# Linear attention: the logits of a tile's two sequences multiply in turn on the upper and the lower array rows

## The diff under test

The two sequences of a tile share one unit of work on PE. For each quarter `j`, the units 2j and 2j+1 are the two sequences: six matmuls of 64 rows each, three products by two sequences, in turn on partitions 0 to 63 and 64 to 127, into two banks. The rounded part fills `cs[:, 0, :]` and the rest `cs[:, 1, :]` (and `xs` alike), so each is made by one operation of 128 partitions in place of two of 64. The pairs are issued after transposes 1, 3, 5, 7 (keys) and 8, 10, 12, 14 (queries); before, units were issued after each of 1 to 14. Units are stored at `place(i)`, so that what follows finds them as before; the transposes of a tile now wait for all its units.

```diff
+        place = lambda i: KC * (i % 2) + i // 2
             def context_rest(t, u):
-                for b in range(2):
-                    dve.wait_ge(s["cs_hi"], t * 2 + b + 1)
-                    nc.vector.tensor_tensor(cs[other(b), b, :], cx[own(b), u, :], cs[own(b), b, :].bitcast(F32),
-                                            ALU.subtract).then_inc(s["cs_lo"], 1)
+                dve.wait_ge(s["cs_hi"], t + 1)
+                nc.vector.tensor_tensor(cs[:, 1, :], cx[:, u, :], cs[:, 0, :].bitcast(F32), ALU.subtract)\
+                    .then_inc(s["cs_lo"], 1)
...
             def context_rounded(t, u):
-                for b in range(2):
-                    nc.scalar.copy(cs[own(b), b, :], cx[own(b), u, :]).then_inc(s["cs_hi"], 1)
+                nc.scalar.copy(cs[:, 0, :], cx[:, u, :]).then_inc(s["cs_hi"], 1)
...
-            def key_logits(t, u, i):
-                if i == 0:
-                    pe.wait_ge(s["cs_lo"], t * 2 + 2)
-                if i < 3:
-                    pe.wait_ge(s["qsub"], at("qsub", t * UN - (0, 2, 1)[i]))
-                else:
-                    pe.wait_ge(s["kexp"], at("kexp", t * UN + i - 2))
-                for w, start in ((w_hi, True), (w_lo, False)):
-                    mm = nc.tensor.matmul(keys_ps(i)[:, :], w[:, 1, P * (i % KC):P * (i % KC) + P], cs[:, i // KC, :],
-                                          start=start, stop=not start)
-                mm.then_inc(s["lg"], 1)
+            PRODUCTS = ((w_hi, 0), (w_hi, 1), (w_lo, 0))
+            def key_logits(t, u, j):
+                if j == 0:
+                    pe.wait_ge(s["cs_lo"], t + 1)
+                for i in (2 * j, 2 * j + 1):
+                    if i < 3:
+                        pe.wait_ge(s["qsub"], at("qsub", t * UN - (0, 2, 1)[i]))
+                    else:
+                        pe.wait_ge(s["kexp"], at("kexp", t * UN + i - 2))
+                for n, (w, x) in enumerate(PRODUCTS):
+                    for b in range(2):
+                        mm = nc.tensor.matmul(keys_ps(2 * j + b)[:, :], w[own(b), 1, P * j:P * j + P], cs[own(b), x, :],
+                                              start=n == 0, stop=n == 2)
+                        if n == 2:
+                            mm.then_inc(s["lg"], 1)
...
+            def query_logits(t, u, j):
+                for i in (2 * j, 2 * j + 1):
+                    if i < 3:
+                        pe.wait_ge(s["kexp"], at("kexp", t * UN + UN - 2 + i))
+                    else:
+                        pe.wait_ge(s["qsub"], at("qsub", t * UN + i - 2))
...
             def pair(t, u):
-                    if i == 1:
-                        logits[0]()
-                        logits[1]()
-                    if 0 < i < 2 * UN - 1:
-                        logits[i + 1]()
+                    if i % 2 and i < UN:
+                        key_logits(t + 1, 1 - u, i // 2)
+                    elif i >= UN and i % 2 == 0:
+                        query_logits(t + 1, 1 - u, (i - UN) // 2)
```

More of the change, by code:

```diff
@@ L1668, in queries @@
                 pool.wait_ge(s["qrcp"], t * UN + i + 1)
-                heads = q[:, u, i, :].rearrange("p (h d) -> p h d", h=H0)
-                nc.gpsimd.tensor_tensor(heads, heads, qrcp[:, u, i, :].unsqueeze(2).to_broadcast([P, H0, DH0]), ALU.mult)\
+                heads = q[:, u, place(i), :].rearrange("p (h d) -> p h d", h=H0)
+                nc.gpsimd.tensor_tensor(heads, heads, qrcp[:, u, place(i), :].unsqueeze(2).to_broadcast([P, H0, DH0]), ALU.mult)\
                     .then_inc(s["q"], 1)
@@ L1713, in normed_rest @@
             def normed_rest(t):
-                for b in range(2):
-                    dve.wait_ge(s["xs_hi"], t * 2 + b + 1)
-                    nc.vector.tensor_tensor(xs[other(b), b, :], xln[own(b), :], xs[own(b), b, :].bitcast(F32),
-                                            ALU.subtract).then_inc(s["xs_lo"], 1)
+                dve.wait_ge(s["xs_hi"], t + 1)
+                nc.vector.tensor_tensor(xs[:, 1, :], xln[:, :], xs[:, 0, :].bitcast(F32), ALU.subtract)\
+                    .then_inc(s["xs_lo"], 1)
             def context_rest(t, u):
-                for b in range(2):
-                    dve.wait_ge(s["cs_hi"], t * 2 + b + 1)
-                    nc.vector.tensor_tensor(cs[other(b), b, :], cx[own(b), u, :], cs[own(b), b, :].bitcast(F32),
-                                            ALU.subtract).then_inc(s["cs_lo"], 1)
+                dve.wait_ge(s["cs_hi"], t + 1)
+                nc.vector.tensor_tensor(cs[:, 1, :], cx[:, u, :], cs[:, 0, :].bitcast(F32), ALU.subtract)\
+                    .then_inc(s["cs_lo"], 1)
             def key_max(t, u, i):
                 dve.wait_ge(s["lg"], at("lg", t * 2 * UN + i + 1))
-                nc.vector.reduce_max(kmax[:, u, i:i + 1], keys_ps(i)[:, :], AX.X, negate=True).then_inc(s["kmax"], 1)
+                nc.vector.reduce_max(kmax[:, u, place(i):place(i) + 1], keys_ps(i)[:, :], AX.X, negate=True)\
+                    .then_inc(s["kmax"], 1)
             def query_shift(t, u, i):
@@ L1731, in query_shift @@
                 heads = queries_ps(i)[:, :].rearrange("p (h d) -> p h d", h=H0)
-                nc.vector.reduce_max(qmax[:, u, i, :], heads, AX.X).then_inc(s["qmax"], 1)
+                nc.vector.reduce_max(qmax[:, u, place(i), :], heads, AX.X).then_inc(s["qmax"], 1)
                 dve.wait_ge(s["qmax"], t * UN + i + 1)
-                nc.vector.tensor_tensor(q[:, u, i, :].rearrange("p (h d) -> p h d", h=H0), heads,
-                                        qmax[:, u, i, :].unsqueeze(2).to_broadcast([P, H0, DH0]), ALU.subtract)\
+                nc.vector.tensor_tensor(q[:, u, place(i), :].rearrange("p (h d) -> p h d", h=H0), heads,
+                                        qmax[:, u, place(i), :].unsqueeze(2).to_broadcast([P, H0, DH0]), ALU.subtract)\
                     .then_inc(s["qsub"], 1)
@@ L1739, in query_sum @@
                 dve.wait_ge(s["qexp"], t * UN + i + 1)
-                nc.vector.reduce_sum(qsum[:, u, i, :], q[:, u, i, :].rearrange("p (h d) -> p h d", h=H0), AX.X)\
+                nc.vector.reduce_sum(qsum[:, u, place(i), :], q[:, u, place(i), :].rearrange("p (h d) -> p h d", h=H0), AX.X)\
                     .then_inc(s["qsum"], 1)
                 dve.wait_ge(s["qsum"], t * UN + i + 1)
-                nc.vector.reciprocal(qrcp[:, u, i, :], qsum[:, u, i, :]).then_inc(s["qrcp"], 1)
+                nc.vector.reciprocal(qrcp[:, u, place(i), :], qsum[:, u, place(i), :]).then_inc(s["qrcp"], 1)
             def mixing(t, u, b):
@@ L1856, in normed_rounded @@
                 act.wait_ge(s["lg"], at("lg", t * 2 * UN))
-                for b in range(2):
-                    nc.scalar.copy(xs[own(b), b, :], xln[own(b), :]).then_inc(s["xs_hi"], 1)
+                nc.scalar.copy(xs[:, 0, :], xln[:, :]).then_inc(s["xs_hi"], 1)
             def key_exp(t, u, i):
@@ L1862, in key_exp @@
                 act.wait_ge(s["kmax"], t * UN + i + 1)
-                nc.scalar.activation(k[:, u, i, :], keys_ps(i)[:, :], ACT.Exp, bias=kmax[:, u, i:i + 1],
-                                     accum_out=ksum[:, u, i:i + 1]).then_inc(s["kexp"], 1)
+                x = place(i)
+                nc.scalar.activation(k[:, u, x, :], keys_ps(i)[:, :], ACT.Exp, bias=kmax[:, u, x:x + 1],
+                                     accum_out=ksum[:, u, x:x + 1]).then_inc(s["kexp"], 1)
             def query_exp(t, u, i):
                 act.wait_ge(s["qsub"], at("qsub", t * UN + i + 1))
-                nc.scalar.activation(q[:, u, i, :], q[:, u, i, :], ACT.Exp).then_inc(s["qexp"], 1)
+                nc.scalar.activation(q[:, u, place(i), :], q[:, u, place(i), :], ACT.Exp).then_inc(s["qexp"], 1)
             def keys_out(t, i):
@@ new lines, in query_logits @@
+            def query_logits(t, u, j):
+                if j == 0:
+                    pe.wait_ge(s["xs_lo"], t + 1)
+                for i in (2 * j, 2 * j + 1):
[3 more added lines that the diff above has]
+                        pe.wait_ge(s["qsub"], at("qsub", t * UN + i - 2))
+                for n, (w, x) in enumerate(PRODUCTS):
+                    for b in range(2):
+                        mm = nc.tensor.matmul(queries_ps(2 * j + b)[:, :], xs[own(b), x, P * j:P * j + P], w[own(b), 0, :],
+                                              start=n == 0, stop=n == 2)
+                        if n == 2:
+                            mm.then_inc(s["lg"], 1)
@@ L1966, in transpose_keys @@
                 b, n = i // KC, i % KC
-                pe.wait_ge(s["kexp"], at("kexp", t * UN + KC * b + KC))
+                pe.wait_ge(s["kexp"], at("kexp", t * UN + UN))
                 for r in range(KC):
@@ L1979, in transpose_queries @@
                 b, n = i // KC, i % KC
-                pe.wait_ge(s["q"], t * UN + KC * b + KC)
+                pe.wait_ge(s["q"], t * UN + UN)
                 for r in range(KC):
@@ L2037, in A @@
             def A(t, u):
```

(6 more changed lines are left out.)

## The program it belongs to

```python
x = x + _L0_xattn_ref(_layernorm(x, axis=-1), ctx_4096, Wq, Wkv, Wout, b_out, g)   # x: (32, 64, 512)

def _L0_xattn_ref(x, context, Wq, Wkv, Wout, b_out, g):      # 8 heads of 64
    q = jnp.einsum('oc,bcn->bon', Wq, x)                     # 512 x 64 by 64 x 512
    kv = jnp.einsum('oc,bcn->bon', Wkv, context)
    k, v = jnp.split(kv, 2, axis=1)
    q = jax.nn.softmax(split_heads(q), axis=-2) * scale      # over the 64 of a head
    k = jax.nn.softmax(split_heads(k), axis=-1)              # over the positions
    ctx = jnp.einsum('bhdn,bhen->bhde', k, v)
    out = jnp.einsum('bhde,bhdn->bhen', ctx, q)
    ...                                                      # Wout, b_out, a norm over channels, g
```

## Baseline

| | us |
|---|---|
| median of 3 runs | 3833.03 (3830.14 to 3837.53) |
| profiled execution, span | 3835.5 |
| PE busy in the span | 3421.5 (89%) |
| DVE busy in the span | 2030.5 (53%) |
| ACT busy in the span | 1240.1 (32%) |
| first and last start of a key logits matmul | 459.1 and 1041.5 |
| PE, DVE, ACT, POOL busy in 600 to 700 | 94.25, 79.39, 61.47, 30.84 |
| granted PE clock in 600 to 700 | 1.00 |

### Profiler output for the unedited kernel

How to read it: one execution, slowest core, us unless ns; L and a number is a source line. 1 busy time by engine, 2 the same in 40 slices (tenths; PEclk the granted TensorE clock), 3 DMA queues, 4 the chain that set the end, 5 groups by cost and what they waited for, 6 DMA issues and landing times. The chain is left out here.

```text
span 3835.5 us, 51359 instructions
## 1 busy us (share of the span) xinstructions
PE 3421.5 (89%) x16992; PEld 2625.8 (68%) x16992; DVE 2030.5 (53%) x3313; ACT 1240.1 (32%) x2647; POOL 1025.9 (27%) x793
## 2 busy tenths in 40 slices
PE   5999789999967869999999999968699999999977
PEld 4888544444436558887888888756588888888744
DVE  6444488888736544455544554454544444444453
ACT  2222255555522112333332332311223333333311
POOL 1333123333310223133232323223422221222120
PEclk8999899999988979999999999989799999999966
DMA  4333400000001011111111111000211111111001
GB/s 139 98 97 95 133 12 16 11 11 16 11 6 66 36 42 33 43 36 46 36 30 44 36 46 31 19 9 3 61 36 55 46 36 54 46 45 45 14 15 44
DMA packets 168740, 162.92 MB, mean 42 GB/s; under 512 B 10576, under 2 KB 142288, under 8 KB 162144
## 3 DMA queue, kind: packets, MB, share of 16 engines
q1 hardware_dynamic: 168672, 162.07, 13.8%
HBM read 123.24 MB, written 38.80 MB: 42 GB/s over the span
## 5 line engine op out<-in xcount | busy, mean ns | idle before, releaser
L843 DVE TENSOR_TENSOR X<-X,at_ps_wo 128x512 f32<-128x512 f32 x256 | 175.8, 687 | 813.9 <-PE at_ps_wo L731 813.9
L731 PE MATMUL at_ps_wo<-at_wo_hi,at_ot_hi 128*128 128x512 f32 x1024 | 434.0, 424 | 82.7 <-DVE at_ot_lo L831 82.7
L675 PE MATMUL at_ps_q<-at_xt_hi,at_wq_hi 128*128 128x512 f32 x1024 | 426.9, 417 | 19.0 <-POOL at_wq_lo L633 19.0
L788 ACT CAST at_ot_hi<-at_ps_pv 128x512 fp32r<-128x512 f32 x256 | 150.1, 586 | 876.6 <-PE at_ps_pv L718 876.3
L675 PE MATMUL at_ps_q<-at_xt_lo,at_wq_hi 128*128 128x512 f32 x1024 | 405.0, 396 | 0.0
L675 PE MATMUL at_ps_q<-at_xt_hi,at_wq_lo 128*128 128x512 f32 x1024 | 404.5, 395 | 0.0
L731 PE MATMUL at_ps_wo<-at_wo_hi,at_ot_lo 128*128 128x512 f32 x1024 | 404.3, 395 | 0.0
L731 PE MATMUL at_ps_wo<-at_wo_lo,at_ot_hi 128*128 128x512 f32 x1024 | 403.4, 394 | 0.0
L653 POOL TENSOR_TENSOR at_prob<-at_prob,at_rc 128x1024 f32<-128x1024 f32 x64 | 121.9, 1904 | 878.0 <-DVE at_rc L871 878.0
L695 PE MATMUL at_ps_sc<-at_k,at_q 128*128 128x64 f32 x2048 | 353.6, 278 | 1.7 <-ACT at_q L776 1.7
L695 PEld LDWEIGHTS at_ps_sc<-at_k,at_q 128*128 128x128 f32 x2048 | 306.2, 193 | 21.0 <-ACT at_q L776 2.9
(11 more groups left out here) (274 smaller groups left out, 7022.3 us busy)
## 6 DMA issues: line engine op xcount, KB each, us to landing
at_v_raw<-v_scratch SPq DMA_DIRECT2D x256, 128.0 KB, 3.0
v_scratch<-kv_vsb SPq DMA_DIRECT2D x32, 512.0 KB, 3.6
kT_scratch<-kv_kts SPq DMA_DIRECT2D x32, 512.0 KB, 4.1
at_wq_raw<-wq_dram SPq DMA_DIRECT2D x16, 1024.0 KB, 5.0
at_k<-kT_scratch SPq DMA_DIRECT2D x64, 256.0 KB, 2.7
at_wo_raw<-wo_dram SPq DMA_DIRECT2D x16, 1024.0 KB, 5.4
kv_kts<-wkv_dram SPq DMA_DIRECT2D x4, 1024.0 KB, 5.8
kv_ct<-ctxT_dram SPq DMA_DIRECT2D x16, 256.0 KB, 4.4
```

The source lines that it names most:

```text
L675: mm = nc.tensor.matmul(q_ps[h % 2][:, :, :], w[:, r, h, :], x[:, r, 512 * (j % SLOTS):512 * (j % SLOTS) + 512], start=r == 0 and i == 0, ...
L731: mm = nc.tensor.matmul(wo_ps[:, :], x[:, t % 2, h, :], w[:, h, :], start=h == 0 and i == 0, stop=h == GROUP - 1 and i == 2)
L788: nc.scalar.copy(by_sequence(ot_hi, t), pv_of_tile).then_inc(s["othi"], 1)
L843: nc.vector.tensor_tensor(tile, tile, wo_ps[:, :], ALU.add).then_inc(s["xacc"], 1)
```

## Measured

Run time went up by 5.3%.

The changed kernel takes 4035.26 us (median of 4 runs, 4033.56 to 4038.11) against 3833.86 us: 201 us more, a ratio of 1.053 (95% interval 1.0516 to 1.0544). The profiled execution is 4033.6 us long. Nearly all of the difference is in this layer: its first and last key logits stood 582.4 us apart before (459.1 to 1041.5) and stand 781.5 us apart after (459.2 to 1240.7), 199 us more.

What follows compares the result with a forecast made beforehand. No engine was taken to bound the whole 38.6 us tile: PE paces the key half, DVE the query half, a chain between. Terms -0.9 - 0.5 + 0.7 = -0.7 us a tile, 16 tiles, -11 us: 3822 us, range 3800 to 3860.

Steps and rivals of the forecast that it cites:

- If upper and lower rows work at the same time, six matmuls take about 0.9 us: On PE, a pair's six matmuls overlap in about three slots, 0.7 us, some 0.9 us with change-over; held four times in five.
- The saving of 0.4 us a pair: On PE in the key half, a pair takes some 0.9 us against 1.3 us; PE's saving mostly not on the path.
- The one rest of 128 partitions brings the first key logits forward by 0.9 us: Chain between the halves, on DVE: one rest takes about half of the old 2.05 us, so -0.9 us a tile.
- In the key half the first query maximum comes an estimated 0.7 us later: Last keys come after transpose 7, first queries one step later behind unit 6's exponential: +0.7 us relative to first key logits.
- In the query half DVE keeps its work; only its waits for PE, 0.5 us in all, can go: Query half, where DVE works nearly without a gap: its work stays, its waits for PE go, -0.5 us a tile.
- The way to the other side: On PE the array halves do not overlap: pairs take 1.5 to 1.6 us, +1.9 us a tile, 3863 us; slower had 0.26.

## Review

### Why the prediction was wrong

The forecast was 11 us less, in a range of 3800 to 3860 us; measured were 201 us more, 4035 us. The main cause is where the pairs of query logits stand in PE's list. A pair is the logits of a tile's two sequences for one quarter of the outputs or positions; a step is one group of transposes. With three of the four pairs of queries moved one step forward and nothing else touched the kernel took 3897 us, 138 us less, and DVE's waits for query logits fell from 81.6 to 16.8 us in 400 us; with the keys' last pair and the first queries moved too it took 3857 us. The kernel before, with its own matmuls in the new places, took 3963 us against 3829 us.

- **If upper and lower rows work at the same time, six matmuls take about 0.9 us.** Right: 0.89 us measured, 766.14 to 767.03. The Trainium skill, "TensorE: Matmul & The Clock Gate", section "The mechanism", says that matmuls on different row groups overlap; the trace agrees, as six slots one after another would be 1.4 us. The saving of 0.4 us a pair against the old price of 1.3 us did not come, because the step ahead of the logits was left out. The first of the new matmuls starts 0.59 us after its transposes, where an old one starts after 0.41 us, and a group of transposes that no longer has logits behind it is followed by other products after 0.58 us. From transposes to what follows, two units issued apart took 2.10 us, and a new pair with the group left empty takes 2.06 us. Against two old units in one burst, in the same place, it is 1.48 against 1.52 us. Either way a pair saves 0.04 us, not 0.4.
- **The one rest of 128 partitions brings the first key logits forward by 0.9 us.** Right in kind, 0.6 us in size: from the rest's start to the first key logits it was 2.19 us and is 1.56 us. The one operation was put at half of the old 2.05 us, but the first of the old two took 1.33 us by itself (756.93), and the new one takes 1.33 us too (808.34). Both started while POOL's multiply of queries was running (to 757.71 and to 809.12); in the first tile, with POOL idle, the new one took 0.69 us.
- **In the key half the first query maximum comes an estimated 0.7 us later.** Mis-sized: 3.4 us (14.5 to 17.9). The last keys came 14.2 us after the first (757.31 to 771.51), where the last unit came after 11.2 us (720.49 to 731.71): they come behind one more group of transposes, and PE now also waits 0.6 us each for ACT's copy of the transposed keys and for its biased output.
- **In the query half DVE keeps its work; only its waits for PE, 0.5 us in all, can go.** This is the step that failed. Where the forecast had 0.5 us less, it was 11.2 us more (21.9 to 33.1), of 14.0 us more in this tile. DVE's work stayed, but whether it would be fed was never followed round through ACT. Before, each unit's logits stood two groups of transposes ahead of the group that needs what is derived from them: PE's transposes n need ACT's copy of n-2, which stands behind the exponential of unit n-1. In pairs after the first, third, fifth and seventh transposes of queries, the even unit comes one step later, so transposes n for an odd n wait for a unit whose logits have only just been issued, and the even ones are held up behind them. The outputs are caught in the same way: they need the copy of transposes 3, behind the exponential of unit 4, whose logits are issued 0.59 us after the transposes right ahead of the outputs; PE waited 2.69 us there, and DVE then 7.76 us for the next logits. PE waits for ACT, ACT for DVE, and DVE then for PE. DVE's waits for query logits went from 4.8 to 81.6 us in 400 us. With the copy put ahead of the exponential on ACT, which opens one link, the kernel took 3974 us, 61 us less: the ring through that copy is a part of the loss, and moving the logits, which gives every unit its step back, brings more.
- **The clock was not thought of.** Behind those waits PE fell to the lower of its two levels: over 400 us of the steady loop the granted clock was 1.00 before and 0.90 after. With 16 idle matmuls a tile, whose results nobody reads, in two of the waits it was 0.99 and the kernel took 3986 us, 49 us less though it did more. The changed kernel is 72 us slower than the old matmuls in the same places, where the clock was 0.97; the lower clock can be 49 us of that, and the other 23 us are not explained. The clock follows the waits: with three pairs of queries a step earlier it is back at 0.97 without idle matmuls, and with the keys' last pair and the first queries earlier too at 0.99. With the exchange on ACT alone it stayed at 0.90, so the 61 us of that run came without it.
- **The way to the other side** was named as no overlap of the two halves of the array, 3863 us. The halves overlap, and the loss came from a place that was not on the list.

What stays open: with the keys' last pair and all pairs of queries issued earlier the kernel is still 28 us slower than before (ratio 1.007). DVE waits 69 us in 400 us for key logits there, against 34.5 us before, which is about 3.5 us a tile more, with the shorter context rest against it; whether that is because a pair of keys must find two of three banks free was not tried with more banks.

### What to carry to other kernels

Where several engines pass a tile round in order, the place of an instruction in its engine's list is a quantity of its own: before units are grouped, write down for each one how many steps lie between its issue and the first instruction of the same engine that needs, through the others, what comes of it. Here one step, for three groups of matmuls a tile, was worth 138 us, and the whole regrouping on PE 0.04 us a pair. Price a group from the start of what stands ahead of it to the start of what follows, and count the places that it leaves empty too: the six matmuls alone looked 0.4 us cheaper.

### What the runs showed of the hardware

- Two waits of PE, 1.74 and 2.69 us with 1.5 us of work between, were followed by some 9 us at half speed (792.21 to about 801.6; outputs 1.94 us for two in place of 1.07). With both waits filled by idle matmuls the same outputs ran at full speed. With the keys' last pair and all queries issued earlier PE waited 1.77 to 1.80 us once a tile at this place; in one of the ten tiles of 600 to 1000 us such a stretch followed still:

```profile
723.14 1.04 PE L2020 MATMUL lin_ps_out<-lin_qT,lin_M 128*64 128x512 f32 x2 [1.80 <-issue]
724.11 0.66 PE L1989 MATMUL lin_ps_t<-ident,lin_q 128*128 128x128 f32 x4
724.71 1.22 PE L1962 MATMUL lin_ps_a<-lin_w_hi,lin_xs 64*128 64x512 f32 x4
```

- Going from a group of 128-row transposes to 64-row matmuls took 0.59 us from start to start, to products of 128 rows and 64 columns 0.58 us, to the old logits of 128 rows and 128 columns 0.41 us. The Trainium skill, "TensorEngine Tiling (Array Packing)", section "Key Properties", says "Mode switching requires drain"; the 0.17 to 0.18 us more agree with it, but no run here takes the drain away by itself.
